# A token-tower kernel: attention moved to 32x32 TensorE tiles, and the order of every engine rewritten

## The chip, the cores and the metric

One core of a Trainium2 chip runs the whole program. It has five engines with instruction queues of their own: TensorE (PE, matmuls into PSUM), VectorE (DVE), ScalarE (ACT), GpSimd (POOL) and SyncE (SP, which here only issues DMAs). They meet through semaphores. The metric is the device time of one execution, in microseconds (us); lower is better.

## The reference

8192 tokens (64 positions of 128 sequences), 256 features. Looked up, corrected by a domain expert, then attention and a feed-forward product with a gate, each with a residual:

```python
base = emb_table[token_ids]; dom = domain_map[token_ids]; out = base
for d in range(8):                      # 8 domains, 32 features each
    mask = (dom == d)[..., None]
    out = out + 0.1 * (base @ W_exp[d].T @ W_proj[d].T) * mask
h = out
x = layernorm(h); q, k, v = (x @ W.T + b for W, b in ((Wq, bq), (Wk, bk), (Wv, bv)))  # 16 heads of 16
q = q / (4 * exp(beta))                 # by head
scores = q @ k.T + bias                 # 0 where diff >= 0, diff % 4 == 0 and diff // 4 < 128, else -inf
ctx = softmax(scores) @ v
h = h + ctx @ Wo.T + bo
tokens = layernorm(h); logits = tokens @ Wg + bg
out = h + (tokens @ We + be) * softmax(logits).max(axis=1)
```

A position sees only positions at a distance of 0, 4, 8, ... behind it. 64 positions fall into four classes of 16, so attention is within groups of 16 tokens: two groups make a block of 32 tokens, and a 32x32 mask serves every block.

## The kernel before

The 8192 tokens are 32 chunks of 256 (two tiles of 128 tokens, four blocks of 32 tokens in each). Each engine runs a hand-written list of steps, `run_steps`: in step n it does its pieces for chunk n - lag, with the lag of each piece given in the list (`chunk_of(2)` is a lag of 2). The engines are not in step with each other; a piece waits on the semaphores that it needs. PE's list has lags of 0 to 5.

A chunk passes through these pieces. POOL gathers the rows of the table (`base`, two indirect DMAs) and the domain numbers (two more, from a table of their own). PE transposes the rows (L742); ACT writes the rounded part `base_hi`, DVE the rest `base_lo`, and every wide product is three matmul passes over such parts: 12 matmuls of 128x128 by 256 columns (L753, L764). The products are expert, tok (back to features), k, q, v, out and the feed-forward one (ffn). DVE masks the expert's output by domain (L590), adds residuals, takes statistics; POOL works out the scalars of both layer norms; ACT normalises. The second factor of each product is transposed first: base, xn1, the context and xn2, four transpositions per chunk.

Attention: ACT writes k to `k_t`, DVE copies it four times with all but one of four heads zeroed (`k_slots`, L619). Score product (L851): for each of two tiles 16 matmuls, 64 rows by 32 columns of the array with 128 moving columns, fp32. DVE adds the mask (L626), takes the maximum (L632); POOL subtracts it (L348); ACT takes the exponential; DVE transposes by blocks (L639). ACT copies v into a diagonal layout `v_diag` with 16 small instructions (L453); the last column there is 1, so the context product (L870, 32 matmuls of 128 rows by 32 columns, 68 moving columns) gives the sum of the probabilities too. DVE divides (L645, L647), PE transposes, ACT and DVE split the result into `ctx_hi` and `ctx_lo` for the out product.

PSUM's eight banks are shared by hand; a piece on PE waits for whoever read the bank last. The program before:

## Time and profile before

| | |
|---|---|
| time, median of 3 runs | 569.77 us (569.71 to 575.34) |
| the profiled execution's own time | 569.85 us |
| its span | 568.1 us |
| mean granted TensorE clock | 0.988 |
| instructions | 19639 |
| busy: PE, DVE, ACT, POOL | 532.8, 462.8, 401.4, 376.2 us |

The span runs from the first to the last instruction of the profiled execution; its own time is that of the same execution as the runs are timed. Busy time of an engine is the union of its instructions' times. A matmul's end is modelled, so the starts tell more than the lengths. A granted clock of 1.00 is TensorE's 2.4 GHz, 0.5 its 1.2 GHz; a figure between them is a mean over a stretch.

### The profile page before, as it was taken

The numbers are of one execution on the slowest core, as the hardware profiler recorded it, in microseconds if no ns is written. First come the engines' busy times: TensorE is split into PE (matmuls) and PEld (weight loads), VectorE is DVE, ScalarE is ACT, GpSimd is POOL, SyncE is SP. The second block draws the span as 40 slices with busy tenths as digits, with TensorE's granted clock in tenths as the row PEclk, the third lists the DMA queues.
The fourth block names the chain that finished last, engine by engine and source line by source line (L and its number), as shares of the span: only waits on it lengthen the run. The fifth ranks groups of instructions, "written<-read, shape, count | busy, mean of one in ns | idle before, by whom it ended". The sixth has DMA issues, their size and how long they took to land.

```text
span 568.1 us, 19639 instructions
## 1 busy us (share of the span) xinstructions
PE 532.8 (94%) x7370; PEld 497.5 (88%) x7370; DVE 462.8 (81%) x1120; ACT 401.4 (71%) x1066; POOL 376.2 (66%) x552
## 2 busy tenths in 40 slices
PE   2569999999999999999999999999999999999973
PEld 2468999999999999999999999999999999999862
DVE  3768888888889888888898888889888888898873
ACT  3238787877877777778777877777778778777831
POOL 5467876777776677777667777776677777743420
PEclk9899999999999999999999999999999999999996
DMA  5010001010111101101111011111101101100011
GB/s 165 18 30 22 20 21 31 29 39 22 39 39 40 39 25 35 40 21 39 39 40 36 24 39 30 32 39 39 41 29 30 40 20 40 40 20 21 21 39 38
DMA packets 20995, 20.04 MB, mean 35 GB/s; under 512 B 8740, under 2 KB 18854, under 8 KB 20902
## 3 DMA queue, kind: packets, MB, share of 16 engines
q1 hardware_dynamic: 15782, 10.36, 5.9%
q0 software_dynamic: 5120, 8.43, 5.4%
q8 instruction: 60, 0.98, 0.7%
q14 instruction: 33, 0.27, 0.2%
HBM read 10.39 MB, written 8.39 MB: 33 GB/s over the span
## 4 chain that ended last, share of the span: by engine, by line
PE 89%; DVE 4%; POOL 2%; issue 2%; ACT 2%; DMA 1%; DVEq 0%; POOLq 0%
PE ps L764 31%; PE ps L753 24%; PE ps L870 12%; PE ps L851 11%; PE ps L742 10%; ACT v_diag L453 1%; POOL base L292 1%; PE ps L788 1%; DMA dom_int<-domain_map,id_sb 1%; POOL dom_int L296 0%; DVE ln_raw L576 0%; DVE v_diag L556 0%; DMA id_sb<-ids 0%; DVE wv_lo L551 0%; POOL ln_rstd L316 0%
## 5 line engine op out<-in xcount | busy, mean ns | idle before, releaser
L453 ACT ACTIVATE v_diag<-ps 32x128 f32<-32x128 f32 x512 | 136.9, 267 | 5.6
L348 POOL TENSOR_TENSOR shifted<-scores,score_max 128x512 f32<-128x512 f32 x64 | 67.2, 1049 | 38.2 <-DVE score_max L632 38.2
L292 POOL DMA_INDIRECT base<-emb_table,id_sb x64 | 68.8, 1076 | 26.8 <-issue 24.4
L400 ACT ACTIVATE xn<-h,ln_shift,ln_rstd 128x256 f32<-128x256 f32 x128 | 69.7, 597 | 8.1 <-POOL ln_shift L323 4.8
L296 POOL DMA_INDIRECT dom_int<-domain_map,id_sb x64 | 60.7, 949 | 19.5 <-issue 19.5
L870 PE MATMUL ps<-v_diag,probs_t 128*32 128x68 f32 x2048 | 70.1, 304 | 0.0
L851 PE MATMUL ps<-k_slots,q_t 64*32 64x128 f32 x2048 | 68.9, 272 | 0.0
L870 PEld LDWEIGHTS ps<-v_diag,probs_t 128*32 128x32 f32 x2048 | 60.7, 126 | 4.6 <-issue 0.3
L851 PEld LDWEIGHTS ps<-k_slots,q_t 64*32 64x32 f32 x2048 | 51.9, 107 | 11.4 <-issue 7.3
L313 POOL TENSOR_TENSOR ln_var<-ln_stat,eps 128x2 f32<-128x2 f32 x64 | 13.4, 209 | 72.7 <-DVE ln_stat L581 72.7
L407 ACT ACTIVATE base_hi<-ps 128x512 fp32r<-128x512 f32 x32 | 19.2, 599 | 56.6 <-PE ps L742 56.6
L412 ACT ACTIVATE expert_hi<-expert_t 128x512 fp32r<-128x512 f32 x32 | 20.2, 632 | 47.9 <-DVE expert_t L590 47.9
L665 DVE TENSOR_REDUCE gate_sum<-gate_exp 128x2 f32<-128x16 f32 x32 | 5.4, 170 | 59.5 <-ACT gate_exp L422 59.5
L619 DVE TENSOR_SCALAR k_slots<-k_t,const_sb 128x512 f32<-128x512 f32 x128 | 53.4, 481 | 0.0
L568 DVE TENSOR_TENSOR xn_lo<-ps,xn_hi 128x512 fp32r<-128x512 f32 x64 | 43.1, 673 | 7.5 <-ACT xn_hi L407 5.3
L576 DVE BATCH_NORM_STATS2 ln_raw<-h 128x6 f32<-128x256 f32 x128 | 47.9, 417 | 1.2
L316 POOL TENSOR_TENSOR ln_rstd<-ln_var,minus_half 128x2 f32<-128x2 f32 x64 | 45.5, 712 | 5.0
L332 POOL TENSOR_TENSOR expert_lo<-expert_t,expert_hi 128x512 fp32r<-128x512 f32 x32 | 41.9, 1311 | 5.2 <-ACT expert_hi L412 4.4
L639 DVE STREAM_TRANSPOSE probs_t<-probs 128x512 f32<-128x512 f32 x64 | 44.5, 698 | 0.0
L632 DVE TENSOR_REDUCE score_max<-scores 128x16 f32<-128x512 f32 x64 | 43.6, 681 | 1.1
L742 PE MATMUL ps<-const_sb,xn 128*128 128x128 f32 x256 | 41.2, 285 | 3.1 <-ACT xn L400 3.1
L626 DVE TENSOR_TENSOR scores<-ps,const_sb 128x512 f32<-128x512 f32 x64 | 43.6, 682 | 0.3 <-PE ps L851 0.3
(122 smaller groups left out, 1881.1 us busy)
## 6 DMA issues: line engine op xcount, KB each, us to landing
out<-out_sb SPq DMA_DIRECT2D x32, 256.0 KB, 2.2
base<-emb_table,id_sb POOLq DMA_INDIRECT x64
dom_int<-domain_map,id_sb POOLq DMA_INDIRECT x64, 2.4
id_sb<-ids SPq DMA_DIRECT2D x32, 1.0 KB, 1.9
w_exp_sb<-w_exp SPq DMA_DIRECT2D x1, 256.0 KB, 2.8
w_proj_sb<-w_proj SPq DMA_DIRECT2D x1, 256.0 KB, 3.0
wq_sb<-wq SPq DMA_DIRECT2D x1, 256.0 KB, 2.7
wk_sb<-wk SPq DMA_DIRECT2D x1, 256.0 KB, 3.1
```

The source lines that it names most:

```text
L292: pool.indirect_dma_start(base[c.par][:, t, :], None, emb_table, bass.IndirectOffsetOnAxis(id_sb[c.par][:, t:t + 1], 0))\
L296: pool.indirect_dma_start(dom_int[c.par][:, t:t + 1], None, domain_map, bass.IndirectOffsetOnAxis(id_sb[c.par][:, t:t + 1], 0))\
L348: pool.tensor_tensor(shifted[t][:, :, :], scores[t][:, :, :], score_max[t][:, :].unsqueeze(2).to_broadcast([128, 16, BLOCK]), ALU.subtract ...
L400: last = act.activation(dst[p][:, t, :], src[:, t, :], ACT.Identity, scale=L["rstd"][p][:, t:t + 1], bias=L["shift"][p][:, t:t + 1])
L453: last = act.activation(v_diag[c.par][32 * u:32 * u + 32, :, b, u, 0:D_HEAD, :], ps_v[32 * b:32 * b + 32, :, 64 * u:64 * u + 64] .rearrang ...
L576: last = dve.bn_stats(L["raw"][p][:, t, :], src[:, t, :])
L619: last = dve.tensor_scalar(k_slots[c.par][:, :, i, :], k_t[c.par][:, :, :], slot_mask[:, i:i + 1], None, ALU.mult)
L742: last = pe.transpose(dst[:, a, t * TILE:(t + 1) * TILE], src[:, t, a * 128:(a + 1) * 128], ident)
L753: last = pe.matmul(dst[:, m, :], w[:, a, m * 128:(m + 1) * 128], src[:, a, :], start=(a == 0 and n == 0), stop=(a == HALVES - 1 and n == 2))
L764: last = pe.matmul(dst[:, t, :], src[:, a, t * TILE:(t + 1) * TILE], w[:, a, :], start=(a == 0 and n == 0), stop=(a == HALVES - 1 and n == 2))
L851: last = pe.matmul(ps_scores[t][32 * u:32 * u + 32, 4 * b:4 * b + 4, :], q_t[c.par][rows, u // 2, cols], k_slots[c.par][rows, u // 2, :, c ...
L870: last = pe.matmul(ps_ctx[32 * b:32 * b + 32, t, 4 * i:4 * i + 4, :], probs_t[c.par][t][:, 4 * b + i, :], v_diag[c.par][:, t, b, :, :, i], ...
```

## The change

**Scores by head pair.** q and k stay in four strips of 32 features, two heads each. ACT writes k twice, each time with one head of the pair scaled to zero (four instructions with a scale and a bias, straight into `k_slots`, which now has 2 slots in place of 4); `k_t` and DVE's copies go. The score product is 64 matmuls in 32x32 tiles, 64 moving columns each, all 16 tiles of the array in turn, into banks 0 to 3. Ahead of them 16 bf16 matmuls write the mask into the same place, by an identity, and the scores add to it.

**Softmax.** DVE takes the maximum straight from PSUM and subtracts it (1024 elements per instruction, both tiles at once), ACT takes the exponential in place, DVE sums and inverts, POOL multiplies, DVE transposes.

**Context by token block.** v is copied once, as it is. 64 matmuls in 32x32 tiles (v stationary, probabilities moving, 64 columns for a pair of heads) give the context already transposed, each head's part and the other's beside it; ACT keeps the even heads (`save_ctx_even`), DVE adds the odd ones (`add_ctx_odd`). The transposition of the context goes; `ctx_hi` and `ctx_lo` are taken from SBUF by ACT and POOL.

**Around it.** The domain number is a 257th column of the table, so POOL gathers twice per chunk and not four times. All token numbers are loaded at once, all weight loads are issued at the start. Every engine's list is new, with lags of 1 to 11 on PE, and so are the homes in PSUM and the waits that guard them.

```diff
-        ps_base_t, ps_attn = halves(2), halves(2)
-        ps_k = halves(3)
-        ps_scores = [ps[:, bank, :].rearrange("p (m t) -> p m t", t=BLOCK) for bank in (3, 2)]
-        ps_ffn = ps[:, 4:6, 0:DIM + N_EXP]
-        ps_dom, ps_expert = ps[:, 4, 0:CHUNK], halves(5)
-        ps_v = halves(6)
-        ps_q, ps_xn1_t, ps_tok = halves(7), halves(7), halves(7)
+        B_SCORES, B_CTX, B_FFN = 0, 0, 6
+        ps_base_t, ps_xn1_t, ps_xn2_t = halves(7), halves(6), halves(4)
+        ps_dom, ps_expert, ps_tok = ps[:, 1, 0:CHUNK], halves(0), halves(5)
+        ps_k, ps_q, ps_v, ps_attn = halves(4), halves(7), halves(4), halves(5)
+        ps_scores = ps[:, B_SCORES:B_SCORES + 4, 0:256].rearrange("p r (n k) -> p r n k", k=BLOCK)
+        ps_ctx = ps[:, B_CTX:B_CTX + 4, 0:256].rearrange("p b (s n) -> p b s n", s=2)
+        ps_ffn = ps[:, B_FFN:B_FFN + 2, 0:DIM + N_EXP]
...
             def save_k(c):
-                for a in range(HALVES):
-                    last = act.activation(k_t[c.par][:, a, :], ps_k[:, a, :], ACT.Identity,
-                                          bias=bk_sb[:, a:a + 1])
+                for a in range(HALVES):
+                    for s in range(2):
+                        last = act.activation(k_slots[c.par][:, a, s, :], ps_k[:, a, :], ACT.Identity,
+                                              scale=in_slot[:, s:s + 1], bias=k_bias[:, s, a:a + 1])
...
-            def save_v_diagonal(c):
-                for b in range(BLOCKS):
-                    for u in range(4):
-                        last = act.activation(v_diag[c.par][32 * u:32 * u + 32, :, b, u, 0:D_HEAD, :],
...
+            def save_v(c):
+                act.activation(v_sb[c.third][:, :, :], ps_v, ACT.Copy).then_inc(v_saved, 1)
...
+            def save_ctx_even(c):
+                after(act, ctx_done, c)
+                act.activation(ctx_even[c.par][:, :, :], ps_ctx[:, :, 0, :], ACT.Copy, scale=in_slot[:, 0:1])\
+                   .then_inc(ctx_even_saved, 1)
...
+            def shift_scores(c):
+                after(dve, max_done, c)
+                dve.tensor_tensor(probs[c.par][:, :, :].rearrange("p (r n) k -> p r n k", r=PAIRS), ps_scores,
+                                  score_max[c.par][:, :].rearrange("p (r n) -> p r n", r=PAIRS).unsqueeze(3)
+                                  .to_broadcast([128, PAIRS, 8, BLOCK]), ALU.subtract).then_inc(scores_shifted, 1)
+            def sum_probs(c):
+                after(dve, exp_done, c)
+                dve.tensor_reduce(prob_sum[c.par][:, :], probs[c.par][:, :, :], AX.X, ALU.add).then_inc(sum_done, 1)
+            def add_ctx_odd(c):
+                after(dve, ctx_even_saved, c)
+                dve.scalar_tensor_tensor(ctx_t[c.par][:, :, :], ps_ctx[:, :, 1, :], in_slot[:, 1:2],
+                                         ctx_even[c.par][:, :, :], ALU.mult, ALU.add).then_inc(ctx_saved, 1)
...
-            def score_product(c, t):
-                for b in range(BLOCKS):
-                    cols = slice(t * TILE + b * BLOCK, t * TILE + (b + 1) * BLOCK)
-                    for u in range(4):
-                        rows = slice(64 * (u % 2), 64 * (u % 2) + 64)
-                        last = pe.matmul(ps_scores[t][32 * u:32 * u + 32, 4 * b:4 * b + 4, :],
-                                         q_t[c.par][rows, u // 2, cols],
-                                         k_slots[c.par][rows, u // 2, :, cols], start=True, stop=True)
+            def score_product(c):
+                after(pe, k_saved, c)
+                after(pe, q_saved, c)
+                after(pe, ctx_saved, c, 2)
+                after(pe, expert_masked, c, -4)
+                for r in range(PAIRS):
+                    for b in range(BLOCKS):
+                        pe.matmul(ps_scores[32 * b:32 * b + 32, r, :, :], ident_bf[32 * r:32 * r + 32, 32 * r:32 * r + 32],
+                                  mask_bf[32 * r:32 * r + 32, :, :], start=True, stop=False)
+                for t in range(2):
+                    for a in range(HALVES):
+                        for r in range(PAIRS):
+                            for b in range(BLOCKS):
+                                rows = slice(32 * r, 32 * r + 32)
+                                cols = slice(t * TILE + b * BLOCK, t * TILE + (b + 1) * BLOCK)
+                                n = 4 * t + 2 * a
+                                last = pe.matmul(ps_scores[32 * b:32 * b + 32, r, n:n + 2, :], q_t[c.par][rows, a, cols],
+                                                 k_slots[c.par][rows, a, :, cols], start=False,
+                                                 stop=(t == 1 and a == 1))
...
             def context_product(c):
-                for t in range(2):
-                    for i in range(4):
-                        for b in range(BLOCKS):
-                            last = pe.matmul(ps_ctx[32 * b:32 * b + 32, t, 4 * i:4 * i + 4, :],
-                                             probs_t[c.par][t][:, 4 * b + i, :],
-                                             v_diag[c.par][:, t, b, :, :, i], start=True, stop=True)
+                after(pe, probs_turned, c)
+                after(pe, scores_shifted, c, -1)
+                for t in range(2):
+                    for a in range(HALVES):
+                        for b in range(BLOCKS):
+                            for r in range(PAIRS):
+                                rows = slice(32 * b, 32 * b + 32)
+                                n = 2 * a + t
+                                last = pe.matmul(ps_ctx[32 * r:32 * r + 32, b, :, 32 * n:32 * n + 32],
+                                                 v_sb[c.third][rows, t, 128 * a + 32 * r:128 * a + 32 * r + 32],
+                                                 probs_t[c.par][rows, r, t, a, :].rearrange("p (s q) -> p s q", s=2),
+                                                 start=True, stop=True)
```

`after(engine, sem, c, back)` waits until the piece that counts `sem` is done for chunk c - back. PE's list of a step is now v (lag 7), out (9), context (8), k (6), xn1's transposition (5), q (6), domains and expert (2), base's transposition (1), xn2's (10), tok (3), scores (6), ffn (11).

On PE before, at the end of a step: the last ffn matmuls, the context product, the second score set, and the next chunk's key product. A row is a line, an operation, output and inputs, the output's size, and what it waits for; x31 means that 31 more stand there.

```order
L764 MATMUL ps<-wf_hi,xn_lo 128x264
L870 MATMUL ps<-v_diag,probs_t 32x68 [waits ctx_saved,ctx_lo_saved,probs_turned1,xn2_lo_saved,probs_turned0,v_saved]
L870 MATMUL ps<-v_diag,probs_t 32x68 x31
L851 MATMUL ps<-k_slots,q_t 32x128 [waits base_lo_saved,scores_masked1,h2_saved,k_spread,q_saved]
L851 MATMUL ps<-k_slots,q_t 32x128 x15
L753 MATMUL ps<-xn_hi,wk_hi 128x256 [waits scores_masked0,k_saved,xn1_lo_saved]
```

The context product stood between the two sets; the first set is ahead of this piece, in front of xn1's transposition.

On PE in the change, where the scores stand now, between tok and ffn (`mask_bf` is the mask, `ident_bf` the identity):

```order
L903 MATMUL ps<-w_proj_lo,expert_hi 128x256
L903 MATMUL ps<-w_proj_hi,expert_lo 128x256
L985 MATMUL ps<-mask_bf,ident_bf 32x256 [waits ctx_saved,expert_masked,q_saved,k_saved]
L985 MATMUL ps<-mask_bf,ident_bf 32x256 x15
L994 MATMUL ps<-k_slots,q_t 32x64 x64
L903 MATMUL ps<-wf_hi,xn_hi 128x264 [waits base_lo_saved,xn1_lo_saved,xn2_lo_saved,wf_split]
```

Both sets are now one run behind tok, with the mask in front; it waits for neither `k_spread` nor `scores_masked`, which are gone, but for the reader of the context before last in its banks (`ctx_saved`) and of the expert product (`expert_masked`).

On PE in the change, the context product, between out and k (`v_sb` is the plain copy of v):

```order
L903 MATMUL ps<-wo_hi,ctx_hi 128x256
L903 MATMUL ps<-wo_lo,ctx_hi 128x256
L903 MATMUL ps<-wo_hi,ctx_lo 128x256
L1009 MATMUL ps<-probs_t,v_sb 32x2x32 [waits scores_shifted,probs_turned]
L1009 MATMUL ps<-probs_t,v_sb 32x2x32 x63
L893 MATMUL ps<-xn_hi,wk_hi 128x256 [waits v_saved,xn1_lo_saved]
```

It moved from between the score sets to behind out, and waits for the subtraction of the next chunk's scores, which have the same banks.

On DVE before, the piece of a step with the gate and the softmax of both tiles (`scores` is the masked copy of a tile's scores, `context` the divided result):

```order
L654 TENSOR_REDUCE gate_max<-ps 128x2 [waits gate_exp_done,ffn_done]
L657 TENSOR_TENSOR gate_shift<-ps,gate_max 128x16 [waits gate_max_done]
L632 TENSOR_REDUCE score_max<-scores 128x16 [waits scores_masked0]
L665 TENSOR_REDUCE gate_sum<-gate_exp 128x2 [waits out_saved,gate_exp_done]
L668 RECIPROCAL gate_best<-gate_sum 128x2 [waits gate_sum_done]
L645 RECIPROCAL prob_inv<-ps 128x32 [waits ctx_turned,ctx_done]
L647 TENSOR_TENSOR context<-ps,prob_inv 128x512 [waits inv_done]
L626 TENSOR_TENSOR scores<-ps,const_sb 128x512 [waits scores_shifted1,scores_done1]
L632 TENSOR_REDUCE score_max<-scores 128x16 [waits scores_masked1]
```

Mask and maximum alternate by tile here, each on what the one before it wrote.

On DVE in the change, from xn1's rest to the subtraction of the maximum (`attention` holds the divided probabilities, `row` the gathered rows):

```order
L674 TENSOR_TENSOR xn_lo<-ps,xn_hi 128x512 [waits xn1_hi_saved]
L712 SCALAR_TENSOR_TENSOR expert_t<-dom_row,const_sb,ps 128x256 [waits expert_done,dom_saved]
L712 SCALAR_TENSOR_TENSOR expert_t<-dom_row,const_sb,ps 128x256
L761 STREAM_TRANSPOSE probs_t<-attention 128x1024 [waits normalised]
L680 TENSOR_TENSOR xn_lo<-ps,xn_hi 128x512 [waits xn2_hi_saved]
L668 TENSOR_TENSOR base_lo<-ps,base_hi 128x512 [waits base_hi_saved]
L721 SCALAR_TENSOR_TENSOR h<-ps,row 128x512 [waits h1_bo_saved,tok_done]
L738 TENSOR_REDUCE score_max<-ps 128x32 [waits scores_done]
L773 TENSOR_REDUCE gate_max<-ps 128x2 [waits ffn_done]
L779 TENSOR_TENSOR gate_shift<-ps,gate_max 128x16 [waits gate_max_done]
L744 TENSOR_TENSOR probs<-ps,score_max 128x1024 [waits max_done]
```

The mask's addition is gone; the maximum and the subtraction read PSUM, for both tiles at once; the domain mask, the transposition and two rests now stand ahead of them, and `base_lo` behind all three, which the ffn product on PE waits for.

## Rows read from the trace of the kernel before

**Rows 1.** The page, parts 1 and 4: busy time by engine, the chain that ended last.

```profile
PE 532.8 (94%) x7370; PEld 497.5 (88%) x7370; DVE 462.8 (81%) x1120; ACT 401.4 (71%) x1066; POOL 376.2 (66%) x552
...
PE 89%; DVE 4%; POOL 2%; issue 2%; ACT 2%; DMA 1%; DVEq 0%; POOLq 0%
```

**Rows 2.** Windows: stretch, its length, then busy us (xinstructions) by engine; PEclk last but two.

```profile
300.47:316.85 16.38, 16.38 (x234) 15.45 (x230) 13.92 (x34) 12.37 (x34) 11.79 (x18) 1.00 0.12 35
...
540.00:568.10 28.10, 14.91 (x152) 12.87 (x144) 15.60 (x42) 6.84 (x15) 4.81 (x10) 0.81 0.11 38
```

**Rows 3.** Timeline of PE, one period: start us, length us, line, operation, xcount.

```profile
300.47 0.39 PE L753 MATMUL ps<-xn_hi,wk_hi 128*128 128x256 f32 x1
...
303.36 0.60 PE L742 MATMUL ps<-const_sb,context 128*128 128x128 f32 x4
303.80 0.60 PE L742 MATMUL ps<-const_sb,xn 128*128 128x128 f32 x4
...
310.62 1.08 PE L851 MATMUL ps<-k_slots,q_t 64*32 64x128 f32 x32
311.63 0.66 PE L742 MATMUL ps<-const_sb,xn 128*128 128x128 f32 x4
...
313.69 2.22 PE L870 MATMUL ps<-v_diag,probs_t 128*32 128x68 f32 x64
315.85 1.08 PE L851 MATMUL ps<-k_slots,q_t 64*32 64x128 f32 x32
316.85 0.39 PE L753 MATMUL ps<-xn_hi,wk_hi 128*128 128x256 f32 x1
```

**Rows 4.** Who PE waited for: us in total, times, longest.

```profile
PE ps L753 <- DVE base_lo L568: 7.2, 2, 4.6
```

**Rows 5.** Windows at the start of a score set; (x) counts what runs in the stretch.

```profile
310.62:310.65 0.03, 0.03 (x5) 0.03 (x4) 0.03 (x1) 0.00 (x0) 0.03 (x1) 1.00 0.00 0
310.65:310.68 0.03, 0.03 (x5) 0.03 (x8) 0.03 (x1) 0.00 (x0) 0.03 (x1) 1.00 0.00 0
...
310.75:310.78 0.03, 0.03 (x8) 0.03 (x8) 0.03 (x1) 0.00 (x0) 0.03 (x1) 1.00 2.11 512
```

**Rows 6.** Groups by line on DVE: xcount | busy us, mean ns of one | idle before.

```profile
L619 DVE TENSOR_SCALAR k_slots<-k_t,const_sb 128x512 f32<-128x512 f32 x128 | 53.4, 481 | 0.0
...
L639 DVE STREAM_TRANSPOSE probs_t<-probs 128x512 f32<-128x512 f32 x64 | 44.5, 698 | 0.0
L626 DVE TENSOR_TENSOR scores<-ps,const_sb 128x512 f32<-128x512 f32 x64 | 43.6, 682 | 0.3 <-PE ps L851 0.3
L632 DVE TENSOR_REDUCE score_max<-scores 128x16 f32<-128x512 f32 x64 | 43.6, 681 | 1.1
...
L590 DVE SCALAR_TENSOR_TENSOR expert_t<-dom_row,const_sb,ps 128x256 f32<-128x256 f32 x64 | 26.8, 459 | 6.7 <-PE ps L753 6.6
L647 DVE TENSOR_TENSOR context<-ps,prob_inv 128x512 f32<-128x512 f32 x32 | 22.1, 692 | 1.1
...
L568 DVE TENSOR_TENSOR ctx_lo<-ps,ctx_hi 128x512 fp32r<-128x512 f32 x32 | 21.8, 680 | 0.6 <-ACT ctx_hi L407 0.6
```

**Rows 7.** Groups by line on ACT, columns as above.

```profile
L453 ACT ACTIVATE v_diag<-ps 32x128 f32<-32x128 f32 x512 | 136.9, 267 | 5.6
...
L407 ACT ACTIVATE xn_hi<-ps 128x512 fp32r<-128x512 f32 x64 | 38.1, 595 | 2.7 <-PE ps L742 2.4
...
L441 ACT ACTIVATE q_t<-ps,q_bias,q_scale 128x256 f32<-128x256 f32 x64 | 32.6, 567 | 3.0 <-PE ps L753 3.0
L429 ACT ACTIVATE k_t<-ps,columns_sb 128x256 f32<-128x256 f32 x64 | 26.8, 470 | 2.6 <-PE ps L753 1.8
...
L393 ACT ACTIVATE dom_row<-ps 128x256 f32<-128x256 f32 x32 | 12.3, 384 | 14.9 <-PE ps L788 14.9
```

**Rows 8.** Groups by line on POOL, columns as above.

```profile
L348 POOL TENSOR_TENSOR shifted<-scores,score_max 128x512 f32<-128x512 f32 x64 | 67.2, 1049 | 38.2 <-DVE score_max L632 38.2
L296 POOL DMA_INDIRECT dom_int<-domain_map,id_sb x64 | 60.7, 949 | 19.5 <-issue 19.5
```

More of the change, by code:

```diff
@@ L117, in build_lm_tower @@
         eps = sb("eps", [128, 2])
-        def pair(name, shape, dt=FP32):
-            return [sb(f"{name}{p}", shape, dt) for p in range(2)]
-        id_sb = pair("id_sb", [128, 2], INT32)
-        dom_int = pair("dom_int", [128, 2], INT32)
-        dom_bf = pair("dom_bf", [128, 2], BF16)
-        def four(name, shape, dt=FP32):
-            return [sb(f"{name}{p}", shape, dt) for p in range(4)]
-        base = pair("base", [128, 2, DIM])
-        base_hi = pair("base_hi", [128, HALVES, CHUNK], FP32R)
@@ L141, in build_lm_tower @@
-        q_t = pair("q_t", [128, HALVES, CHUNK])
-        k_t = pair("k_t", [128, HALVES, CHUNK])
-        k_slots = pair("k_slots", [128, HALVES, 4, CHUNK])
-        v_diag = pair("v_diag", [128, 2, BLOCKS, 4, D_HEAD + 1, 4])
-        scores = pair("scores", [128, 16, BLOCK])
-        shifted = pair("shifted", [128, 16, BLOCK])
-        probs = pair("probs", [128, 16, BLOCK])
-        probs_t = [[sb(f"probs_t{p}{t}", [128, 16, BLOCK]) for t in range(2)] for p in range(2)]
-        score_max = pair("score_max", [128, 16])
@@ L162, in build_lm_tower @@
-        gate_shift = pair("gate_shift", [128, 2, N_EXP])
-        gate_exp = pair("gate_exp", [128, 2, N_EXP])
-        gate_sum = pair("gate_sum", [128, 2])
-        gate_best = pair("gate_best", [128, 2])
+        row = bufs(4, "row", [128, 2, ROW], INT32)
+        base = [tile[:, :, 0:DIM].bitcast(FP32) for tile in row]
+        dom_int = [tile[:, :, DIM] for tile in row]
+        dom_bf = bufs(3, "dom_bf", [128, 2], BF16)
+        dom_row = bufs(3, "dom_row", [128, CHUNK])
+        base_hi = bufs(2, "base_hi", [128, HALVES, CHUNK], FP32R)
@@ new lines, in build_lm_tower @@
+        ctx_even = bufs(2, "ctx_even", [128, BLOCKS, 128])
+        ctx_t = bufs(2, "ctx_t", [128, BLOCKS, 128])
+        ctx_hi = bufs(2, "ctx_hi", [128, HALVES, CHUNK], FP32R)
+        ctx_lo = bufs(2, "ctx_lo", [128, HALVES, CHUNK], FP32R)
+        h2 = bufs(4, "h2", [128, 2, DIM])
+        xn2 = bufs(2, "xn2", [128, 2, DIM])
+        xn2_hi = bufs(2, "xn2_hi", [128, HALVES, CHUNK], FP32R)
+        xn2_lo = bufs(2, "xn2_lo", [128, HALVES, CHUNK], FP32R)
+        out_sb = bufs(2, "out_sb", [128, 2, DIM])
@@ L279, in _ @@
+            run_steps(step)
             for p in range(2):
@@ L354, in _, with divide_probs, fill_scalars @@
-            pool.wait_ge(s_setup_g, 4)
+            def divide_probs(c):
+                after(pool, inv_done, c)
+                pool.tensor_tensor(attention[c.par][:, :, :], probs[c.par][:, :, :],
+                                   prob_inv[c.par][:, :].unsqueeze(2).to_broadcast([128, 32, BLOCK]),
+                                   ALU.mult).then_inc(normalised, 1)
+            def fill_scalars(c):
+                for tile, value in ((minus_half, -0.5), (minus_one, -1.0), (one, 1.0), (eps, LN_EPS)):
+                    pool.memset(tile[:, :], value).then_inc(scalars_ready, 1)
+                pool.wait_ge(scalars_ready, 4)
@@ L571, in statistics, with save_base_lo @@
[L571 to L574 removed]
+                last.then_inc(wf_folded, 1)
+            def save_base_lo(c):
+                after(dve, base_hi_saved, c)
+                dve.tensor_tensor(base_lo[c.par][:, :, :], ps_base_t, base_hi[c.par][:, :, :].bitcast(FP32),
+                                  ALU.subtract).then_inc(base_lo_saved, 1)
@@ L679, in step @@
+                last.then_inc(out_saved, 1)
             def step(chunk_of):
+                if (c := chunk_of(4)) is not None:
+                    if c.k == 0:
+                        split_biases(c)
                 if (c := chunk_of(0)) is not None:
-                    save_lo(c, ps_base_t, base_hi, base_lo, base_hi_saved, base_lo_saved, expert_done)
-                if (c := chunk_of(4)) is not None:
-                    save_lo(c, ps_ctx_t, ctx_hi, ctx_lo, ctx_hi_saved, ctx_lo_saved, attn_done)
@@ L737, in _ @@
+                if (c := chunk_of(5)) is not None:
+                    if c.k == 0:
+                        split_wo(c)
+                if (c := chunk_of(7)) is not None:
+                    add_ctx_odd(c)
+                if (c := chunk_of(8)) is not None:
+                    statistics(1, c)
+                    aggregate(1, c)
+            run_steps(step)
         @block.tensor
@@ L962, in _ @@
-            run_steps(pe, step)
+                if (c := chunk_of(6)) is not None:
+                    score_product(c)
+                if (c := chunk_of(11)) is not None:
+                    feed_forward(c)
+            run_steps(step)
 def lay_out_constants():
```

1077 lines of the change are left out of this document (548 added, 529 removed).

## The prediction

> **What bounds the kernel now.** The page's first two parts come first: TensorE (PE) is busy for 94% of the span and the chain that ended last lies on it for 89% [rows 1]. A busy PE can still be waiting inside, so the next view is a stretch of the steady part: from one chunk's key product to the next is 16.38 us, and in it PE has no idle time, VectorE (DVE) works 13.92 us, ScalarE (ACT) 12.37 and GpSimd (POOL) 11.79 [rows 2, 3]. So the period is PE's own work, and what leaves PE shortens it until another engine is in the way. The timeline of that stretch shows the attention pieces [rows 3]: two score sets, 310.62 to 311.63 and 315.85 to 316.85 (1.01 and 1.00 us), the context product, 313.69 to 315.85 (2.16 us), and the transposition of the context, 303.36 to 303.80 (0.44 us). Together 4.61 of 16.38 us. The rest, 11.77 us, is seven products of 12 matmuls (about 10.35 us, 1.48 each), three transpositions and the domain spread (0.1).
>
> **The sum for now.** 32 chunks of 16.38 us are 524.2 us; the span is 568.1, so 43.9 us are filling and draining. PE waits 7.2 us for base_lo there [rows 4], and in the last 28.1 us it is busy for 14.91 at a mean granted clock of 0.81 [rows 2]. The profiled execution took 569.85 us, 1.75 more than its span; the median of the runs is 569.77, so the one profiled stands for them.
>
> **The score product.** It goes from two sets of 16 program matmuls (64x32 tiles, 128 columns) to one set of 64 in 32x32 tiles with 64 columns, and each is a load and a matmul twice (the timeline counts 32 for 16) [rows 3]. 16 mask matmuls are new. So a chunk has 144 pairs in place of 64. What does a pair cost? In the old set the tiles work side by side: in the first 0.03 us (33 ns by the stretch asked for) four loads and four matmuls start (a fifth running matmul is the product before), in the next 27 ns four more loads and no matmul, and the next four matmuls only in the stretch from 310.75 [rows 5]. A set is eight such rounds in 1.00 us, about 0.11 us a round with 0.12 for its ends. So the tile sets the pace and not the pair: a pair costs 33/4, some 8 ns, where another tile is free. Sixteen tiles then need 16 x 8 = 0.13 us a round, a little more than a tile's own 0.11. One mask round and eight score rounds: 9 x 0.13 + 0.12 = 1.3 us, against 2.01 now.
>
> **The context product.** 32 matmuls in tiles of all 128 rows by 32 columns become 64 in 32x32 tiles, 128 pairs: 8 x 0.13 + 0.12 = 1.2 us, against 2.16. Its output is already turned, so the four transpositions of 0.44 us go. PE's period: 16.38 - 4.61 + 2.5 = 14.27 us. Bounds for the 2.5: with rounds of 0.11, 17 x 0.11 + 0.24 = 2.1 (period 13.9); if 16 tiles manage only two thirds of that overlap, 17 x 0.2 + 0.24 = 3.6 (period 15.4). I take 2.5, nearest to the bursts seen.
>
> The rows make it 8 ns from one matmul's start to the next on another tile. TensorE: Matmul & The Clock Gate (the Trainium skill, section "Wait — 56ns, not 53.3ns?") says that start-to-start "never drops below ≈25 ns however small N is". By that floor 272 pairs would be 6.8 us, the period 18.6 and the time 634 us, an estimate from that page. The trace does not agree for different tiles: four starts in 33 ns. The last rival but one is the case of that kind, priced from rows.
>
> **The other engines, per chunk.** DVE loses the four slot copies (53.4/32), the mask (43.6/32), the division of the context (22.1/32) and ctx_lo (21.8/32): 4.40 us. It gains the subtraction of the maximum on 1024 elements (as two mask instructions, 1.36), the sum (as two maxima, 1.36) and ctx_odd (as the division, 0.69): 13.92 - 4.40 + 3.41 = 12.9 us [rows 2, 6]. ACT loses 16 diagonal copies (136.9/32 = 4.28) and gains save_v and ctx_even (as xn1_hi, 0.59 each) and two more key evictions (0.84 at 0.42): 10.1 us [rows 2, 7]. POOL loses two domain gathers (60.7/32) and two subtractions (67.2/32), and gains a division of 1024 elements and ctx_lo (three of 1.05): 10.9 us [rows 2, 8]. All stay under 14.27, so they cost nothing unless their order makes PE wait.
>
> **Where the order may make PE wait.** One path is nearly as long as PE's. The feed-forward product waits for base_lo, whose bank it takes. From the end of the key product the chain is: four key evictions with a scale (0.51 each, as q_t, not 0.42), xn1_hi 0.59, two query evictions 1.02, dom_row 0.38, all one after another on ACT; then on DVE the domain mask 0.84, the transposition of the probabilities 1.39, xn2_lo 0.68, base_lo 0.68 [rows 6, 7]. That is 7.6 us. PE does three transpositions, three products, the spread and the scores meanwhile: 1.32 + 4.44 + 0.1 + 1.3 = 7.2. The wait is 0 if the instructions overlap a little, 0.7 if hand-offs add; I take 0.3. Queued behind it are only the feed-forward product and whatever follows on PE, and DVE's gate maximum waits for that product. Period 14.57 us.
>
> TensorEngine Tiling (Array Packing) (the Trainium skill, Performance Considerations, PSUM bottleneck) warns that tiling speeds up PE but not the eviction of PSUM, which may then bind. Here the rows leave DVE 12.9 of 14.57 us, so by them it comes close and does not bind; the first rival is that case.
>
> **Filling and draining.** 43.9 us now. The base transposition, its eviction and the expert product stood in one step; now the product stands a step later, so I take off the 7.2 us of waiting for base_lo and keep the rest: 36.7. The domain number now arrives with its row and all weight loads go out at once, which helps; PE's deeper lags (1 to 11 in place of 0 to 5) mean more steps that are only partly filled, which hurts. Bounds: 30 and 46.
>
> **Forecast.** 32 x 14.57 = 466.2, + 36.7 = 502.9 of span, + 1.75 = 504.7, so 505 us, 11% less.
>
> **Rivals.**
> - *DVE binds.* Now DVE idles 16.38 - 13.92 = 2.46 us in each period [rows 2]. If it keeps idling as much, since its queue is in order and the four banks that scores, context and expert product share make it wait by turns, the period is 12.9 + 2.46 = 15.4 us: 493 + 38.5 = 531 us. For it: its slack shrinks to 1.7 us. Against it: DVE was 85% busy and PE never waited.
> - *The deeper pipeline eats part.* If filling and draining grow with the lags, from 43.9 to twice that (PE spans ten lags where it spanned five): 466 + 88 + 2 = 556 us. Against it: 7.2 us of the present 43.9 come from a chain with no lag at all.
> - *Slower: pairs do not overlap over 16 tiles.* If each pair takes what it takes now on average, 1.00/32 = 31 ns in the scores and 2.16/64 = 34 ns in the context, the tiled sets need 144 x 0.031 + 128 x 0.034 = 8.8 us, the period is 20.6 us and the time 32 x 20.6 + 38.5 = 698 us. It decides from where the sets together need over 4.84 us (period 16.61, the present time), some 17 ns a pair. Against it: the bursts of 8 ns [rows 5].
> - *Nothing changes*: the sets need near 4.8 us. No row points there.
>
> **How the numbers follow.** Chances: forecast 0.68, DVE binds 0.15, deeper pipeline 0.06, slower 0.07, no change 0.04. The forecast's own range: low 32 x 13.9 + 31.7 = 477, high 32 x 15.1 + 47.7 = 531 (3.2 us of sets, 0.5 of waiting, 46 of filling). It with most of the second case makes 478 to 540. Within 1% of 570 is what a measurement of this kernel cannot tell from no change. The first three cases are faster by over 1%, together 0.89, of which I give 0.01 to the slower side for a worse mixture: faster 0.88, same 0.04, slower 0.08.
>
> **What would show it.** In the profile after: the distance from one key product to the next (14.6); the mask and scores on PE as one run of about 1.3 us and the context of about 1.2, with 16 matmuls starting in about 0.13 us; no context transposition; PE without idle time in the middle but for some 0.3 us ahead of the feed-forward product, released by base_lo; DVE at 12.9, ACT at 10.1, POOL at 10.9 us per period; first and last chunks together some 37 us over 32 periods. I am wrong if the sets take longer than 3.6 us, if PE waits over a microsecond per chunk for DVE or ACT, or if the clock does not stay at 1.00 while the small tiles run.

## The result, and the profile after

The change took the median from 572.7 us (569.7 to 575.3, 14 runs) to 565.7 (559.7 to 569.5, 14 runs); the ratio is 0.984, with an interval of 0.981 to 0.988. Some executions are slow, at a lower granted clock, and the ratios here and below leave them out, as do the times of the experiments. The change is 1.6% faster, where 505 us, 11%, was forecast; 565.7 lies outside the range of 478 to 540. The profiled execution took 563.5 us.

The page after, parts 1, 3 and 4, answers to [rows 1]; of part 3 the queue that carries instructions is shown.

```profile
PE 504.3 (90%) x11850; PEld 470.8 (84%) x11850; DVE 420.4 (75%) x889; ACT 331.2 (59%) x650; POOL 335.4 (60%) x488
...
q8 instruction: 94, 1.54, 1.1%
...
PE 86%; issue 6%; DVE 3%; POOL 2%; ACT 1%; DMA 1%; DVEq 0%; POOLq 0%
```

Two things are new. TensorE runs 11850 matmuls in place of 7370, and "issue", time in which an engine waited for nothing that the profile shows, went from 2% to 6% of the chain. PE's waits say where it sits (us in total, times, longest); the kernel before has no such row for PE:

```profile
PE ps L994 <- issue: 12.8, 14, 2.0
...
PE ps L1009 <- issue: 7.7, 8, 1.2
...
PE ps L893 <- DVE base_lo L668: 2.6, 2, 1.3
```

L994 is the score product, L1009 the context product. The wait for base_lo while the kernel fills is 2.6 us where it was 7.2 [rows 4]. One period after, as a window (length, then busy us by engine, PEclk last but two) and as PE's timeline, answers to [rows 2, 3]:

```profile
289.25:305.28 16.03, 15.24 (x371) 14.29 (x370) 12.54 (x28) 10.11 (x21) 10.39 (x16) 1.00 0.12 36
```

```profile
289.25 0.33 PE L985 MATMUL ps<-mask_bf,ident_bf 32*32 32x256 bf16 x16
289.37 1.18 PE L994 MATMUL ps<-k_slots,q_t 32*32 32x64 f32 x93
291.30 0.56 PE L994 MATMUL ps<-k_slots,q_t 32*32 32x64 f32 x35 [0.75 <-issue]
291.80 0.39 PE L903 MATMUL ps<-wf_hi,xn_hi 128*128 128x264 f32 x1
...
296.25 1.48 PE L1009 MATMUL ps<-probs_t,v_sb 32*32 32x64 f32 x128
297.65 0.39 PE L893 MATMUL ps<-xn_hi,wk_hi 128*128 128x256 f32 x1
...
305.29 0.33 PE L985 MATMUL ps<-mask_bf,ident_bf 32*32 32x256 bf16 x16
```

The context took 1.40 us (296.25 to 297.65). The scores ran 93 pairs, stood still from 290.34 (the last start) to 291.30, and went on. Two readings of the trace say why.

**Where the stops are.** Counting PE's instructions in the trace (loads, matmuls, semaphore waits), every stop of this kind comes after the same number modulo 256. A chunk is 756 instructions, 12 short of three times 256, so the place drifts through it: context, then key product, scores, feed-forward, context again.

**What ends them.** Queue q8 brings PE's instructions in packets of 16 KB: 94 packets for some 24,190 instructions, about 256 each; the kernel before needed 60. The trace's DMA records give the packet ahead of each stop:

| packet starts | landed | last PE start before the stop | next PE start | after landing | PE instructions so far |
|---|---|---|---|---|---|
| 253.37 | 254.38 | 254.63 | 255.73 | 1.35 | 10689 |
| 271.23 | 272.19 | 272.55 | 273.58 | 1.39 | 11457 |
| 288.92 | 289.81 | 290.34 | 291.30 | 1.49 | 12225 |
| 305.09 | 306.43 | 306.42 | 307.70 | 1.27 | 12993 |

Rows are 768 = 3 x 256 instructions apart. Over 25 stops between 60 and 480 us, PE goes on 1.21 to 1.57 us (median 1.36) after the packet has landed. So it looks as if PE has run out of instructions; the experiments test that.

**Clock.** After some stops the granted clock falls to its lower level, 1.2 GHz, for 3.4 us. Windows of the work before a stop, the stop and the stretch with the fall:

```profile
251.70:254.63 2.93, 2.93 (x114) 2.73 (x113) 2.93 (x6) 2.27 (x5) 2.40 (x5) 1.00 0.04 11
254.63:255.73 1.10, 0.22 (x24) 0.05 (x8) 0.60 (x2) 0.00 (x0) 1.10 (x2) 1.00 0.00 0
257.33:260.73 3.40, 3.40 (x19) 3.40 (x18) 2.62 (x7) 0.73 (x2) 1.82 (x3) 0.50 0.29 77
```

That happens four times in the middle; three of these chunks take 17.7 to 17.8 us, the fourth 16.3.

The new groups of the other engines, from the page's part 5 (answers to [rows 6 to 8]):

```profile
L505 ACT ACTIVATE k_slots<-ps,k_bias,const_sb 128x256 f32<-128x256 f32 x128 | 61.8, 562 | 31.8 <-PE ps L893 31.6
...
L366 POOL TENSOR_TENSOR attention<-probs,prob_inv 128x1024 f32<-128x1024 f32 x32 | 61.3, 1917 | 17.4 <-DVE prob_inv L756 17.2
...
L738 DVE TENSOR_REDUCE score_max<-ps 128x32 f32<-128x1024 f32 x32 | 39.2, 1224 | 23.5 <-PE ps L994 21.8
...
L751 DVE TENSOR_REDUCE prob_sum<-probs 128x32 f32<-128x1024 f32 x32 | 38.3, 1198 | 4.5 <-ACT probs L525 4.4
```

They sit idle ahead of these (VectorE 23.5 us for the scores), and PE waits 3.1 us at most in the whole run for any one piece of theirs, so none of them holds PE. From one key product to the next (chunks 7 to 27) the mean is 16.31 us, against 16.33 before: the steady part gained nothing. Of the 6.4 us of span, 5.7 came from filling and draining, 568.1 - 32 x 16.33 = 45.5 before and 561.7 - 32 x 16.31 = 39.8 after.

### The profile page after: what moved, and what is told of

Its sections match the earlier page's. It is cut to its first block, busy times and chain, and to the rows that moved or that the text cites. A ratio compares the mean times of both kernels' runs of the same rounds, so it can differ in the third digit from the quotient of the medians.

```text
span 561.7 us, 26421 instructions
## 1 busy us (share of the span) xinstructions
PE 504.3 (90%) x11850; PEld 470.8 (84%) x11850; DVE 420.4 (75%) x889; ACT 331.2 (59%) x650; POOL 335.4 (60%) x488
## 3 DMA queue, kind: packets, MB, share of 16 engines
HBM read 10.39 MB, written 8.39 MB: 33 GB/s over the span
## 4 chain that ended last, share of the span: by engine, by line
PE 86%; issue 6%; DVE 3%; POOL 2%; ACT 1%; DMA 1%; DVEq 0%; POOLq 0%
PE ps L903 33%; PE ps L893 26%; PE ps L883 8%; PE ps L994 8%; PE ps L1009 8%; PE ps L985 2%; DMA row<-table,id_sb 1%; PE ps L924 1%; POOL row L304 1%; POOL ctx_lo L349 0%; ACT xn L456 0%; DVE base_lo L668 0%; POOL attention L366 0%; DMA id_sb<-ids 0%; DVE wq_lo L604 0%
## 5 line engine op out<-in xcount | busy, mean ns | idle before, releaser
L349 POOL TENSOR_TENSOR ctx_lo<-ctx_t,ctx_hi 128x512 fp32r<-128x512 f32 x32 | 41.2, 1289 | 112.0 <-ACT ctx_hi L479 112.0
L505 ACT ACTIVATE k_slots<-ps,k_bias,const_sb 128x256 f32<-128x256 f32 x128 | 61.8, 562 | 31.8 <-PE ps L893 31.6
L304 POOL DMA_INDIRECT row<-table,id_sb x64 | 64.8, 1012 | 17.3 <-issue 14.3
L366 POOL TENSOR_TENSOR attention<-probs,prob_inv 128x1024 f32<-128x1024 f32 x32 | 61.3, 1917 | 17.4 <-DVE prob_inv L756 17.2
L994 PE MATMUL ps<-k_slots,q_t 32*32 32x64 f32 x4096 | 52.8, 224 | 12.9 <-issue 12.8
L994 PEld LDWEIGHTS ps<-k_slots,q_t 32*32 32x32 f32 x4096 | 44.8, 103 | 17.8 <-issue 15.5
L738 DVE TENSOR_REDUCE score_max<-ps 128x32 f32<-128x1024 f32 x32 | 39.2, 1224 | 23.5 <-PE ps L994 21.8
L1009 PE MATMUL ps<-probs_t,v_sb 32*32 32x64 f32 x4096 | 48.9, 225 | 8.8 <-issue 7.7
L1009 PEld LDWEIGHTS ps<-probs_t,v_sb 32*32 32x32 f32 x4096 | 41.2, 103 | 15.6 <-issue 10.2
L903 PE MATMUL ps<-wf_hi,xn_hi 128*128 128x264 f32 x128 | 41.1, 321 | 4.2 <-DVE out_sb L804 2.2
L359 POOL TENSOR_TENSOR h_bo<-h,bo_sb 128x512 f32<-128x512 f32 x32 | 40.8, 1276 | 0.0
```

The lines of the kernel that those rows point to most:

```text
L304: pool.indirect_dma_start(row[c.quad][:, t, :], None, table, bass.IndirectOffsetOnAxis(id_sb[:, 2 * c.k + t:2 * c.k + t + 1], 0))\
L366: pool.tensor_tensor(attention[c.par][:, :, :], probs[c.par][:, :, :], prob_inv[c.par][:, :].unsqueeze(2).to_broadcast([128, 32, BLOCK]), ...
L505: last = act.activation(k_slots[c.par][:, a, s, :], ps_k[:, a, :], ACT.Identity, scale=in_slot[:, s:s + 1], bias=k_bias[:, s, a:a + 1])
L903: last = pe.matmul(dst[:, t, :], src[:, a, t * TILE:(t + 1) * TILE], w[:, a, :], start=(a == 0 and n == 0), stop=(a == HALVES - 1 and n == 2))
L994: last = pe.matmul(ps_scores[32 * b:32 * b + 32, r, n:n + 2, :], q_t[c.par][rows, a, cols], k_slots[c.par][rows, a, :, cols], start=False, ...
L1009: last = pe.matmul(ps_ctx[32 * r:32 * r + 32, b, :, 32 * n:32 * n + 32], v_sb[c.third][rows, t, 128 * a + 32 * r:128 * a + 32 * r + 32], p ...
```

## The experiments

Theory A: in the tile sets PE uses its instructions faster than they arrive, and stops at a packet's end. Theory B: the pairs are simply slower than forecast, and the stops would cost the same wherever they fall. Steady period always means the mean distance of key products, chunks 7 to 27.

**Move the packet's end.** Instructions are added so that a chunk is 768: six mask matmuls in each, and 68 more once in the first kernel, 83 in the second.

```diff
+                for n in range(6 + (68 if c.k == 0 else 0)):       # second kernel: 83
+                    b = n % BLOCKS
+                    pe.matmul(ps_scores[32 * b:32 * b + 32, 0, :, :], ident_bf[0:32, 0:32], mask_bf[0:32, :, :],
+                              start=True, stop=True)
                 for r in range(PAIRS):
                     for b in range(BLOCKS):
```

> Six more mask pairs in each chunk (and 68 more once, before the first chunk's scores) make every chunk 768 instructions of TensorE long, three packets of 256, so that the end of a packet falls at the same place in every chunk: near the middle of the score set. Theory A (the instructions arrive too slowly: TensorE stops where a packet ends inside a tile set): no stop over 0.3 us in the steady part, 15.1 to 15.4 us from one key product to the next in place of 16.2, and about 563.5 - 32 x 0.95 = 533 us. Theory B (the time is lost in the pairs themselves, at 11 ns each, and the stops would come anyway): 6 x 0.011 us more per chunk, 566 us, with stops as now. If the drops of the granted clock follow the stops, they go as well.

> The same six mask pairs per chunk, and 83 in place of 68 once at the start: 30 instructions more in the whole program. The end of a packet now falls some 116 instructions behind the start of the scores, a place where the changed kernel had its longest stops. Theory A: a stop of 1.1 to 1.6 us in every chunk, 16.3 to 17 us from key product to key product, 570 to 585 us, so 35 us or more above the kernel with 68. Theory B: the same time as that one within 1 us.

Measured: 563.2 us (0.978, 0.975 to 0.982) and 594.2 us (1.036, 1.030 to 1.042), steady periods 15.54 and 17.09. Thirty instructions that change no result make 31 us. PE's timeline around the context, first kernel, then second:

```profile
253.23 1.48 PE L1013 MATMUL ps<-probs_t,v_sb 32*32 32x64 f32 x128
```

```profile
227.87 1.46 PE L1013 MATMUL ps<-probs_t,v_sb 32*32 32x64 f32 x126
230.80 0.29 PE L1013 MATMUL ps<-probs_t,v_sb 32*32 32x64 f32 x2 [1.47 <-issue]
```

The second stops in every chunk, two matmuls before the context's end, and not behind the start of the scores, where a stop was expected. Theory B, by which both take the same time, is out. What separates the two is the block of 256 ahead of a packet's end: in the steady part PE went through the shortest in 2.64 us in the first kernel, without a stop behind it, and through the one ahead of every stop in 1.68 us in the second. Theory A's numbers missed too. The 594 is over its 570 to 585. The 563 is over the 533: its steady part is 0.77 us a chunk shorter (15.54, where 15.1 to 15.4 was expected), but before chunk 7 it had lost 12 us (that key product starts at 146.3 and not at 134.4), with stops of up to 2.7 us and a clock of 0.5 for twice 6.8 us, since the added instructions moved the packet ends there too; the next run tests that.

**The same from chunk 6 on.** `range(0 if c.k < 5 else 6 if c.k > 5 else 101)` in that loop.

> The six mask pairs per chunk again, but only from chunk 6 on, and 101 pairs once in chunk 5, so that the first five chunks run as in the changed kernel and the packet ends fall as in the kernel with 68 from then on. Theory A (packets of 256 instructions set the stops): 15.3 to 15.6 us a chunk over some 22 chunks in place of 16.3, so about 563.5 - 22 x 0.8 = 546 us; what the kernel with 68 lost was lost before its sixth chunk. If the good place of the packet ends is always paid for elsewhere (rival), about 563 again.

553.3 us (0.966, 0.962 to 0.970; the profiled execution took 549.0). The steady period, 15.48, is as A expects, and the rival is out; the time is 7 us over the 546 expected, of which the key product of chunk 7 shows 2.3 (136.8 where it was 134.4).

**Fewer instructions.** `q_t`, `k_slots`, `v_sb`, `attention` and `probs_t` become bf16, a coarser rounding of these operands; a program matmul is then one pair.

```diff
-        q_t = bufs(2, "q_t", [128, HALVES, CHUNK])
+        q_t = bufs(2, "q_t", [128, HALVES, CHUNK], BF16)
...
```

> Queries, keys, values and probabilities of the tile sets are kept as bf16, so each program matmul of the two sets is one pair and not two (a coarser rounding of these four operands): 128 pairs, 256 instructions, fewer per chunk. Both theories take off 128 x 11 ns = 1.4 us per chunk. Theory A: the stops go too, 16.2 - 1.4 - 1.2 = 13.6 us a chunk if VectorE (12.6 us of work) does not make TensorE wait, about 480 us. Theory B: 14.8 us a chunk, about 519 us.

482.6 us (0.839, 0.837 to 0.841), steady period 13.76, no stop between 110 and 400 us. This is the kernel that beats both. Page part 1, then one period's window and its two sets:

```profile
PE 446.8 (92%) x7754; PEld 418.9 (87%) x7754; DVE 416.9 (86%) x889; ACT 327.8 (68%) x650; POOL 335.2 (69%) x488
```

```profile
251.93:265.70 13.77, 13.58 (x256) 12.85 (x256) 12.54 (x28) 10.08 (x21) 10.45 (x16) 1.00 0.14 41
```

```profile
252.05 0.77 PE L994 MATMUL ps<-k_slots,q_t 32*32 32x64 bf16 x64
...
257.41 0.68 PE L1009 MATMUL ps<-probs_t,v_sb 32*32 32x64 bf16 x64
```

**The same operands, the old count.** Each tile matmul of that kernel is issued twice in a row (scores doubled, context written twice).

> The kernel with bf16 operands, but each of its 128 tile matmuls is issued twice, so TensorE has as many instructions as in the changed kernel (the scores come out doubled, the context is written twice with the same value). If the gain of bf16 was the number of instructions (theory A), the stops come back and the time is 550 us or more. If it was bf16 itself or the work of the pairs alone (theory B), it is the 482.6 of that kernel plus 128 pairs of 9.5 ns in 32 chunks, 39 us: about 522.

564.5 us (0.985, 0.979 to 0.991). Neither bf16 nor the pairs' own time (128 pairs more, 39 us) gives that: an undisturbed score set takes 1.31 us and a context set 1.18, less than in the changed kernel, and the count brings the stops back at the same number modulo 256. Its waits, in an execution of 572.7 us with more falls of the clock:

```profile
PE ps L996 <- issue: 11.1, 12, 1.5
...
PE ps L1015 <- issue: 8.4, 6, 1.8
PE ps L903 <- issue: 5.3, 5, 1.6
```

**Half of the reduction**: bf16 in the context product alone (`v_sb`, `attention`, `probs_t`).

> The changed kernel with bf16 in the context product alone (values, attention, its transposition); the scores stay as they are. 628 instructions a chunk, between the 756 with stops of about 1.2 us a chunk and the 500 without. Theory A: the undisturbed pieces are 15.07 - 0.80 = 14.3 us; the score set of 288 instructions can still hold a whole packet, so stops remain, but for one set and not two: some 0.6 us a chunk, 14.9, about 563.5 - 32 x 1.4 = 519 us. Theory B: 16.3 - 0.8 = 15.5 us, about 538 us.

521.1 us (0.910, 0.906 to 0.914), steady period 14.87, as A expects. Two chunks on end, one without a stop and one with:

```profile
239.08 1.52 PE L994 MATMUL ps<-k_slots,q_t 32*32 32x64 f32 x128
...
253.86 1.10 PE L994 MATMUL ps<-k_slots,q_t 32*32 32x64 f32 x87
255.80 0.40 PE L994 MATMUL ps<-k_slots,q_t 32*32 32x64 f32 x32 [0.84 <-issue]
```

**The price of the supply.** Each score matmul four times (scores four times as large): first four in a row on one tile, then the whole set gone through four times.

> The changed kernel with each score matmul issued four times in a row (the scores come out four times as large): a score set becomes 16 + 512 pairs, 1056 instructions, four packets. It measures the price of an instruction that has to come from memory: nothing else waits inside the set. Theory A: a packet's 256 instructions take as long as a fetch, some 2.8 to 3.4 us by the shortest distances between two stops so far, so the set takes about 1.4 + 3 x 3.2 = 11 us, with stops 256 instructions apart, and the time is near 563.5 + 32 x 8.5 = 835 us. Theory B (pairs at 11.4 ns): 6.0 us a set and 563.5 + 32 x 4.4 = 704 us.

> The same count as before, but the whole score set is gone through four times, so that one pair after the other goes on changing its tile; with four in a row on one tile the set took 24.6 us and the clock fell to 0.5, which measured the tile and not the supply. Theory A: after the packet already there, each 256 instructions take a fetch, 2.8 to 3.4 us, so a set of four packets is 10 to 12 us with stops of 1.4 to 2 us some 256 instructions apart, and the time is near 563.5 + 32 x 9 = 850 us. Theory B: 512 pairs at 11.4 ns, 6 us a set, about 704 us.

The first took 1347.8 us and missed both theories: a set takes 24.6 us, with hardly an "issue" wait, and the granted clock is at 0.5 through much of it (window of 10 us within a set):

```profile
645.00:655.00 10.00, 10.00 (x194) 10.00 (x191) 0.00 (x0) 0.00 (x0) 0.00 (x0) 0.51 0.04 12
```

194 matmuls in 10 us are 52 ns each: at this clock, pairs on one tile hardly overlap. A block of 256 instructions then takes some 6 us, and the supply keeps up. The second, with as many instructions, took 956.6 us, 12.9 us a set. Its timeline and waits:

```profile
456.61 1.68 PE L994 MATMUL ps<-k_slots,q_t 32*32 32x64 f32 x128 [1.40 <-issue]
460.36 1.96 PE L994 MATMUL ps<-k_slots,q_t 32*32 32x64 f32 x128 [2.07 <-issue]
464.10 1.95 PE L994 MATMUL ps<-k_slots,q_t 32*32 32x64 f32 x128 [1.79 <-issue]
467.57 0.90 PE L994 MATMUL ps<-k_slots,q_t 32*32 32x64 f32 x41 [1.52 <-issue]
```

```profile
PE ps L994 <- issue: 182.7, 110, 2.6
```

128 pairs, a stop, 128 pairs. Over 90 such blocks a packet takes 3.16 to 4.03 us, median 3.47: a packet starts some 1.1 us after the block before is entered, is 0.9 to 1.45 us on its way, and PE goes on 1.4 us later. That is 27 ns a pair when each packet has to be waited for, where a pair takes 11 when its instructions are there. The price per packet is a little over the 2.8 to 3.4 expected; the time is over A's 850 also because the granted clock is at 0.5 for 10 to 14 us of each chunk.

**Split the sets.** Each set is cut in two by token tile with a wide product between; the second try sends the scores earlier.

```diff
+                    context_product(c)          # token tile 0
...
                     output_product(c)
...
-                    context_product(c)
+                    context_half(c, 1)
...
+                    score_half(c, 1)            # first try: behind feed_forward; second: ahead of it
```

> Each tile set is cut in two halves by token tile, with a wide product between them: scores of tile 0, feed-forward, scores of tile 1, value product, context of tile 0, output product, context of tile 1. No instruction more or fewer. Theory A: 256 instructions in a row now hold at least one wide product of 1.48 us, so stops are under 0.7 us and rare; 15.2 to 15.6 us a chunk (two more changes between tiles and wide products, 0.2 us), about 535 us. Theory B: no gain, and two more changes cost 0.2 us: 16.4 us, about 570 us. A rival to both: the maximum on VectorE now waits for the later scores, and VectorE becomes the one that TensorE waits for.

> The split sets once more, with the scores earlier: scores of tile 0, token projection, scores of tile 1, feed-forward, value product, context of tile 0, output product, context of tile 1. The scores end 3.0 us ahead of the context and not 1.45, so the wait of the context for the shifted scores of VectorE (1.45 us a chunk in the first split) should go. The first half of the scores may wait some 0.3 us for the masked expert values. Theory A: no stops, 15.4 to 15.8 us a chunk, about 545 us. Theory B (stops have nothing to do with how many tile instructions stand in a row): 16.4 us or more, 570 us.

600.3 us (1.044, 1.042 to 1.047) and 591.6 us (1.031, 1.026 to 1.035): both missed, and I had taken the halves to be free, where each half of a context takes 0.78 us (1.41 for the whole before). Their waits, first try (top), then second:

```profile
PE ps L1018 <- DVE probs L744: 33.8, 29, 1.2
...
PE ps L1018 <- issue: 5.5, 9, 0.8
PE ps L998 <- issue: 3.4, 4, 1.5
```

```profile
PE ps L1018 <- DVE probs L744: 11.8, 30, 1.2
PE ps L1018 <- issue: 9.7, 14, 0.9
...
PE ps L998 <- issue: 6.2, 10, 2.0
PE ps L985 <- DVE expert_t L712: 3.3, 5, 0.9
```

The first wait is the context waiting in 29 chunks until VectorE has read the scores out of the shared banks 0 to 3, which is the rival that the text named. In the second it is shorter. Stops are there in both, so one wide product between the halves was not room enough in these two orders. So the split tells nothing for theory B, and does not confirm the part of A that said where stops are safe.

**Is 11 ns the tile's or PE's?** The order inside a set is changed to `r = (b + d) % PAIRS`.

> Only the order inside the two tile sets is changed: one pair after the other now goes to another row group and another column group (r = b + d), where four in a row shared their row group before. Theory issue (a pair costs 11 ns because TensorE takes no more of them): an undisturbed score set stays 1.46 us and a context set 1.41. Theory tiles (neighbours in one row group hold each other up): the sets fall towards the 8 ns forecast, 1.0 to 1.2 us each. The total changes by less than 1% by either, since shorter sets make longer stops.

559.6 us (0.976, 0.970 to 0.983, two runs); undisturbed sets 1.45 and 1.41 us, as without it: neighbours in one row group are not the reason, and what sets the 11 ns stays open. With bf16 a pair takes 9.5 ns in the context (0.61 us for 64), the mask's 7 (0.12 us for 16). This kernel too stops 21 times between 100 and 480 us, for up to 1.8 us from start to start, but its clock does not fall once there, and its steady period is 16.06 us.

**What the change is worth without the limit.** The kernel before with the same operands in bf16.

> The kernel before the change with the same four operands in bf16 (queries, key slots, the diagonal of values, probabilities). It asks what the change is worth where the supply of instructions is no limit: its sets shrink from 64 and 64 pairs to 32 and 32. If a pair there keeps its 31 to 33 ns, a chunk loses 1.0 us of scores and 1.05 of context, 16.33 - 2.05 = 14.3 us, and the time is about 570 - 66 = 505 us, 4 to 5% over the changed kernel with bf16 (482.6). If bf16 were the whole of that gain, it would be at 483 as well.

568.2 us (0.992, 0.988 to 0.995), steady period 16.23 where 14.3 was expected. Its sets did shrink, to 0.34 and 0.62 us, but PE waits instead. The chain, PE's waits, and one period's window:

```profile
DVE 42%; ACT 24%; issue 21%; PE 7%; POOL 3%; DVEq 1%; DMA 1%; ACTq 0%; POOLq 0%
```

```profile
PE ps L742 <- DVE context L647: 44.2, 30, 2.8
PE ps L764 <- DVE ctx_lo L568: 13.1, 28, 1.6
```

```profile
200.00:216.20 16.20, 14.17 (x168) 12.91 (x167) 13.89 (x34) 12.21 (x33) 11.70 (x18) 1.00 0.12 34
```

The issue share of this chain is short gaps between an instruction of VectorE or ScalarE and the next, 0.57 us at most in the period from 249.65. Their busy time in a period is nearly that of the kernel before (13.89 and 12.21 us, where it was 13.92 and 12.37), so their chain stood some 0.1 us behind PE before the change. With bf16 in both, the change is worth 568.2 to 482.6 us, 15%.

## Why the prediction was wrong

- **What bounds.** PE did bound the kernel before, but the step "what leaves PE shortens it until another engine is in the way" hid that the next bound lay at 16.23 us. It did no harm here, since the change shortens that chain too.
- **Score product.** The mask took 0.12 us (forecast 0.13 a round). An undisturbed score set took 1.46, 11.4 ns a pair on the mean, where 8 were read off a burst of four [rows 5]. Mask and scores: 1.58 and not 1.3. This term was mis-sized: in the second half of a set pairs start 10.3 ns apart (8.3 with bf16), there is a pause of some 0.1 us near its start, and 0.14 us pass from the last start to the next piece. It is not what took the time out of the range (see the sum).
- **Context product.** Undisturbed 1.41 us and not 1.2, 11.0 ns a pair. With stops, the means over 22 steady chunks are 1.97 (scores) and 1.74: with the mask 3.8 us, over the 3.6 given as the point from which the forecast fails.
- **The step that failed** is the one from the array to the period: PE was to be "without idle time in the middle" but for 0.3 us, and it stood still 20 times in 22 chunks for want of instructions. The sum costed each instruction by its time on the array and put its supply at nothing without a reason, though a chunk went from 484 to 756 instructions. The case "slower: pairs do not overlap" named 31 to 34 ns a pair; the supplied rate is 27, but it binds only where a packet comes too late, not for every pair. Runtime: NRT & Kernel Launch (the Trainium skill, section "Instruction fetch mechanics") says that instructions are refilled in blocks of 256; the trace agrees, with some 24,190 instructions in 94 packets. It adds "The cost of crossing a 16 KiB boundary is one DMA tail-bump, mostly hidden": that held in the steady part before, with no stop, and does not hold here, with stops of up to 1.5 us in the steady part and 2.8 in the set gone through four times.
- **The other pieces.** Products took 0.3 us more: the expert product 1.70 for 1.50 and the token projection 1.60 for 1.39, both with new neighbours. The wait of feed-forward for base_lo, 0.3 us forecast, is not in the waits after. It appears at a period of 13.8 us, with bf16: 4.0 us in 20 waits.
- **Sum.** 14.57 + 0.49 (sets) + 0.31 (other pieces) - 0.30 (wait) = 15.07 us, the sum of the undisturbed pieces. The 22 chunks from 109.5 to 467.7 us took 26.6 us more than that: 20 stops, start to start, are 20.6, and four stretches of 3.4 us at half the clock lose up to 1.7 each, 6.8. Without them 32 x 15.07 + 39.8 + 1.8 = 524 us would have been inside the range. The upper end of the forecast's own range was also added up too low: 11.77 + 3.2 + 0.5 is 15.5 us a chunk and not 15.1, so 543 us and not 531; 565.7 is beyond that as well.
- **Other engines.** 12.9, 10.1 and 10.9 us were forecast for DVE, ACT and POOL; the window shows 12.54, 10.11 and 10.39. That is close, and VectorE did not bind.
- **Filling and draining** was to fall by 7.2 us, the wait for base_lo, and fell by 5.7; that wait itself lost 4.6. The forecast of 36.7 met 39.8. The deeper pipeline did not eat the gain.
- **The clock** did not stay at 1.00, which the last part named as a way to be wrong: in the middle it fell four times, each time after a stop. What makes it fall stays open: with other orders of the tiles as many stops brought no fall, with bf16 small tiles ran at 1.00 for a whole period, and with each score matmul four times in a row they ran at 0.51 without a stop.
- **The floor of 25 ns** from one start to the next (TensorE: Matmul & The Clock Gate, the Trainium skill, section "Wait — 56ns, not 53.3ns?"): after the change a context set starts 128 matmuls in 1.41 us, 11 ns each, so the trace still disagrees for pairs that go from tile to tile.

Open: what sends a packet's request. In the kernel gone through four times packets start 0.8 to 1.75 us after PE entered the block before; in the changed kernel some start 3 to 5 us after it, so that even a slow block can end in a stop; most of these start 0.98 to 1.18 us after one of several semaphore waits in PE's queue had passed. That such a wait holds the request back was not tried.

## What to carry to other kernels

When a change trades few large matmuls for many small ones, count instructions as well as array time: look for "issue" waits that recur at a fixed number of instructions, and lay the packets of the instruction queue beside them. Here a block of 256 that was nearly all tile instructions ended in a stop. The same tiling was worth 1.6% with 756 instructions a chunk and 15% with 500 (one pass in place of two, in both kernels), while one pass alone gave the kernel before 0.8%: the gain needs both. Before crediting an engine with the whole period, ask what the next bound is: here it lay some 0.1 us behind.

## What the runs showed of the hardware

- In the changed kernel a packet of 256 instructions is 0.88 to 1.45 us on its way, and PE goes on 1.2 to 1.6 us after it has landed; one after the other, in the set gone through four times, 3.5 us a packet.
- Thirty more instructions without effect, which move the packets' ends, make 563 us into 594.
- Pairs that go from tile to tile, two on each in fp32, take 11 ns on the mean of a set (1.41 us for 128) in both orders tried, and 9.5 ns in bf16, with one on each; eight in a row on one tile start 52 ns apart, at the lower clock.
- The granted clock fell to 0.5 for 3.4 us after four of the 20 stops (1.55 us before 151.05, 1.10 before 255.73), and not after others as long (1.22 us at 356.40), nor after any of 21 in the kernel with the other order.
